# Routed experts of a transformer kernel: inner rows turned by a transposing DMA instead of TensorE, with GpSimd's weight preparation reordered

## The chip, the core and the metric

The kernel runs on one core of a Trainium2 chip. A core has five engines with a queue of instructions each: TensorE (PE, matrix products; PEld is its loading of the stationary operand), VectorE (DVE), ScalarE (ACT), GpSimd (POOL) and SyncE (SP), which issues DMAs. They run side by side and meet only at semaphores. The metric is the device time of one execution in microseconds (us); lower is better.

## The reference

Two layers act on 32 sequences of 128 rows of 256 numbers. Layer 0: attention, then a feed-forward part with 8 experts, of which each row uses two, beside a shared one. Layer 1: a second attention, then a feed-forward part whose hidden width of 1,024 is mixed by two butterfly transforms. The part that matters here:

```python
# layer 0: every row goes to its two best experts
logits = einsum('bsd,de->bse', x, Wr) * SCALE
_, idx = top_k(logits + rb, 2)
h = einsum('bsd,edh->bseh', x, W1) * silu(einsum('bsd,edh->bseh', x, W3))
expert_out = einsum('bseh,ehd->bsed', h, W2)          # d = 256, h = 512
# layer 1: for each of 10 stages of a butterfly over 1,024 features
na  = w[..., 0, 0] * a + w[..., 0, 1] * b              # a, b: features 2**stage apart
nb2 = w[..., 1, 0] * a + w[..., 1, 1] * b
```

## The kernel before

The program has five stages that follow each other: attention with the router, the shared expert with the routing, the routed experts, the second attention, the butterfly part. All of the change lies in the third, the routed experts.

The routing has sorted the rows by expert into xs_d, padded to tiles of 128 rows of one expert; NE = 71 tiles are worked through. For tile t, TensorE turns its rows (`input_rows`, XB), multiplies them with the gate weights (Ge) and the inner weights (Ue), 6 products each, turns the inner rows he (`inner_rows`, HT, 4 transposes in float32) and multiplies them with the output weights (Ye, 12 products). Each operand is kept as two float16 halves (HI, and LO for the rest), so each product is made three times (PARTS).

ACT computes silu of Ge (sg), makes the HI halves of xT and hT; DVE makes the LO halves, the product he and the scaled copy ye of Ye. SP loads tile t + 4 (xe, L1026) and stores ye (ys_d, L1029). The order of every queue is written out by hand: TensorE's in one loop over t, which does HT(t-1), Ge(t), XB(t+1), Ue(t), at some tiles a fold, and Ye(t-1). hT has two buffers, and so have he, Ge, Ue and Ye.

Beside that, GpSimd prepares the last stage's weights. It turns the first 7 stages of both butterflies (within blocks of 128 features) into block-diagonal factors bdiag: 14 factor stages (L1209 to L1216 on bw, each with a load of 1 MB that is issued two stages ahead, L1196). Then it combines the blocks of the down weights wdn over the remaining 3 stages (`between_blocks`, 12 pairs). When that is done (FOLD_AT), TensorE multiplies bdiag into the weights: the bias at tile MID = 43 (`fold_bias`, L1076) and one block a tile in the 16 tiles after it (`fold`, L1070), each copied back by DVE (`folded`, L1134). After 9 of these GpSimd combines the blocks of the up weights wut (12 pairs, up to FOLDED_AT). DVE takes the largest absolute value of wdn, and at tile LATE = 64 that of wut (`largest`, L1142). The rotation of a pair of blocks is four products and two sums:

```python
TT(out=t[0], in0=w(aa), in1=a, op=ALU.mult).then_inc(s_bo, 1)
...
TT(out=a, in0=t[0], in1=t[1], op=ALU.add).then_inc(s_bo, 1)
count[0] += 1
link(TT(out=b, in0=t[2], in1=t[3], op=ALU.add))
```

At the front of the stage GpSimd issues eleven loads that count on s_bl (wut, its bias column, ub, wdn, wl and six small ones, big) and two of bw, and waits for all eleven.

Of the kernel before, what the change touches and what calls it, by code (L numbers as in the profile page):

```python
# [4 lines left out]
F32 = mybir.dt.float32  # L5
# [8 lines left out]
P = 128  # L14
# [42 lines left out]
def build_program(nc, x, ctx_in, Wr, rb, W1, W2, W3, Ws1, Ws2, Ws3, w_cq, b_cq, w_c, b_c, w_q, b_q,  # L57
# [32 lines left out]
    with ctx:  # L90
# [877 lines left out]
        with ExitStack() as ph:  # L968
# [5 lines left out]
            hT = sb("hT", [P, 2, 2, HC, P], F16)  # L974
# [12 lines left out]
            HT = ph.enter_context(nc.psum_tensor("HT", [P, HC, P], F32))  # L987
            Ye = [ph.enter_context(nc.psum_tensor(f"Ye{i}", [P, D], F32)) for i in range(2)]
            XT, Wf, Bf = XB[:, 0:C, :], XB[:, C:2 * C, :].rearrange("p c n -> p (c n)"), XB[:, C, 0:FC]
# [3 lines left out]
            s_hT, s_hTe, s_ye, s_yc = (sem(n) for n in ("s_hT", "s_hTe", "s_ye", "s_yc"))  # L993
# [6 lines left out]
            MID, LATE = 43, 64  # L1000
            s_bw = sems("s_bw", 2)
            with nc.Block() as block:  # L1002
                @block.sync
                def _(sp):
# [11 lines left out]
                    for t in range(-2, NE + 1):  # L1016
# [10 lines left out]
                        if t >= 1:  # L1027
                            sp.wait_ge(s_yc, t)
                            sp.dma_start(ys_d[(t - 1) * P:t * P, :], ye[:, (t - 1) % 2, :]).then_inc(s_yst[(t - 1) % 2], 16)  # L1029
# [4 lines left out]
                def _(pe):  # L1034
                    def input_rows(t):
                        if t < NE:
# [7 lines left out]
                            if MID + 1 < t <= MID + 2 * FC + 2:  # L1044
                                pe.wait_ge(s_bv, t - MID - 1)
# [3 lines left out]

                    def inner_rows(t):  # L1050
                        if t >= 0:
                            pe.wait_ge(s_he, t + 1)
                            if t >= 1:
                                pe.wait_ge(s_hTe, t)
                            for c in range(HC):
                                last = nc.tensor.transpose(HT[:, c, :], he[:, t % 2, c * P:(c + 1) * P], ident[:, :])  # L1056
                            last.then_inc(s_hT, 1)
# [10 lines left out]
                    def fold(i):  # L1068
                        b, w = i % FC, (wut, wdn)[i // FC]
                        nc.tensor.matmul(Wf, bdiag[:, i // FC, b * P:(b + 1) * P], w[:, b, 0:D],  # L1070
                                         start=True, stop=True).then_inc(s_bm, 1)

                    def fold_bias():
                        pe.wait_ge(s_bo, FOLD_AT)
                        for b in range(FC):
# [4 lines left out]
                    before = None  # L1080
                    for t in range(NE + 1):
                        e = pe.value_load(tile_expert[0:1, t:t + 1], min_val=0, max_val=E - 1) if t < NE else None
                        inner_rows(t - 1)
# [872 lines left out]
```

## Time and profile before

| what | value |
|---|---|
| median of 3 runs | 1090.66 us (1089.87 to 1090.72) |
| profiled execution, its own time | 1091.84 us |
| span of the profile | 1090.3 us |
| mean granted clock of TensorE | 0.978 |
| busy share PE / DVE / ACT / POOL | 91% / 67% / 51% / 52% |
| first Ge to last ye in the routed experts | 365.58 to 709.40 us |

All rows come from the one profiled execution; the time before the span's start and after its end is the 1.5 us between 1091.84 and 1090.3. In a timeline each row has the start in us from the span's start, the duration in us, engine, line, operation, what is written and read, the number of instructions merged, and in brackets how long the engine was idle before and what ended that. Matmuls overlap in their pipeline, so a merged row lasts a little beyond the next one's start; starts are the better measure.

### The profile page before, as it was taken

Reading aid. Unit: us, or ns where it says so; the run is one execution under the profiler, and the core shown is the slowest. Engines: PE = TensorE matmul, PEld = TensorE weight load, DVE = VectorE, ACT = ScalarE, POOL = GpSimd, SP = SyncE. Lnnn points to the kernel's source line nnn. Section 1 sums busy time; section 2 is a strip of 40 time slices with the busy share of each in tenths; the row PEclk is TensorE's granted clock in tenths of the full one; section 3 lists DMA queues with packets and bytes.
Section 4 is the critical chain, followed back from the end, with each engine's and each line's share of the span. In section 5 each row is a group of like instructions: output and inputs, shape, how many; then the busy total and the mean of one; then the engine's idle time right before and its main releaser. Section 6 shows DMA issues by size and latency. Waiting matters only on the chain. (4 is left out here: it accounts for less than half of the span.)

```text
span 1090.3 us, 27288 instructions
## 1 busy us (share of the span) xinstructions
PE 991.8 (91%) x9398; PEld 771.0 (71%) x9398; DVE 726.7 (67%) x1700; ACT 551.5 (51%) x1123; POOL 562.8 (52%) x743
## 2 busy tenths in 40 slices
PE   5999999678999799999999999949999987999998
PEld 3666666457888566666666666638888875989897
DVE  6999999757777344444444446469999964565653
ACT  5999999633555233333332223234434425666664
POOL 6777777204766399999970591067666411000000
PEclk9999999979999999999999999969999998999999
DMA  4554444246998745454111112224444211111110
GB/s 139 158 162 156 152 154 138 95 148 222 384 380 276 198 156 180 175 174 136 59 56 52 50 50 70 82 87 126 132 121 131 87 49 50 54 46 50 47 50 29
DMA packets 113819, 137.96 MB, mean 127 GB/s; under 512 B 12352, under 2 KB 102432, under 8 KB 111904
## 3 DMA queue, kind: packets, MB, share of 16 engines
q1 hardware_dynamic: 104464, 101.63, 29.2%
q0 software_dynamic: 9232, 34.67, 9.4%
q8 instruction: 79, 1.29, 0.5%
q14 instruction: 44, 0.36, 0.1%
HBM read 83.96 MB, written 52.30 MB: 125 GB/s over the span
## 5 line engine op out<-in xcount | busy, mean ns | idle before, releaser
L1114 ACT CAST hT<-HT 128x512 f16<-128x512 f32 x71 | 41.5, 585 | 185.8 <-PE HT L1056 185.8
L1063 PE MATMUL Ye<-wm,hT 128*128 x852 | 105.2, 273 | 1.7 <-DVE hT L1148 1.5
L1063 PE MATMUL Ge<-wm,xT 128*128 x426 | 104.6, 382 | 1.0 <-DVE xT L1152 1.0
L1063 PE MATMUL Ue<-wm,xT 128*128 x426 | 104.0, 380 | 0.0
L1063 PEld LDWEIGHTS Ye<-wm,hT 128*128 128x128 f16 x852 | 83.1, 98 | 25.9 <-issue 3.1
L936 POOL DMA_INDIRECT xs_d<-ht,slot x64 | 69.1, 1080 | 59.8 <-DVE slot L852 30.5
L1891 PE MATMUL H<-T6s,wm 128*128 128x256 f16 x768 | 96.1, 276 | 1.4 <-DVE T6s L1827 1.4
L1863 ACT ACTIVATE gf<-H,bup,wdesc 128x256 f32<-128x256 f32 x128 | 71.8, 563 | 50.6 <-DVE g L1832 34.2
L1903 PE MATMUL Y<-wm,g 128*128 128x256 f16 x768 | 93.8, 273 | 1.4 <-DVE g L1832 1.4
L1832 DVE SCALAR_TENSOR_TENSOR g<-gf,g 128x512 f16<-128x512 f32 x64 | 44.3, 692 | 69.1 <-ACT g L1868 69.1
L353 DVE TENSOR_REDUCE nmx<-S 128x8 bf16<-128x1024 f32 x64 | 78.4, 1224 | 10.4 <-PE S L532 7.4
L1891 PEld LDWEIGHTS H<-T6s,wm 128*128 128x128 f16 x768 | 76.0, 99 | 11.8 <-DVE T6s L1827 2.1
L1353 POOL DMA_INDIRECT yg<-ys_d,slot x64 | 64.4, 1006 | 38.4 <-POOLq L1002 21.1
L1903 PEld LDWEIGHTS Y<-wm,g 128*128 128x128 f16 x768 | 75.0, 98 | 10.5 <-DVE g L1832 2.0
L1148 DVE TENSOR_TENSOR hT<-HT,hT 128x512 f16<-128x512 f32 x71 | 49.1, 691 | 46.4 <-ACT hT L1114 46.4
L1771 POOL TENSOR_TENSOR rs<-mv,epsc 128x2 f32<-128x2 f32 x15 | 2.9, 195 | 141.0 <-DVE mv L1795 141.0
L1152 DVE SCALAR_TENSOR_TENSOR xT<-XB,xT 128x256 f16<-128x256 f32 x71 | 30.1, 424 | 66.8 <-ACT xT L1125 66.8
L1119 ACT ACTIVATE sg<-Ge 128x512 f32<-128x512 f32 x71 | 42.4, 597 | 52.9 <-PE Ge L1063 52.9
L431 ACT ACTIVATE pT<-ST 128x1024 f32<-128x1024 f32 x64 | 68.0, 1062 | 1.0 <-PE ST L564 0.9
L1063 PEld LDWEIGHTS Ge<-wm,xT 128*128 128x128 f16 x426 | 41.9, 98 | 35.9 <-issue 2.1
L1063 PEld LDWEIGHTS Ue<-wm,xT 128*128 128x128 f16 x426 | 41.8, 98 | 34.9 <-issue 0.5
L1159 DVE SCALAR_TENSOR_TENSOR he<-Ue,sg 128x512 f32<-128x512 f32 x71 | 49.1, 691 | 18.7 <-PE Ue L1063 18.7
(272 smaller groups left out, 2494.2 us busy)
## 6 DMA issues: line engine op xcount, KB each, us to landing
stage<-in_L_ffn_W_dram SPq DMA_DIRECT2D x24, 512.0 KB, 7.7
xs_d<-zeros SPq DMA_DIRECT2D x36, 256.0 KB, 2.5
ys_d<-ye SPq DMA_DIRECT2D x71, 128.0 KB, 1.7
xe<-xs_d SPq DMA_DIRECT2D x69, 128.0 KB, 2.2
bw<-in_L_ffn_up_weights_dram POOLq DMA_DIRECT2D x7, 1024.0 KB, 6.1
bw<-_L_ffn_down_weights_dram POOLq DMA_DIRECT2D x7, 1024.0 KB, 5.1
xb<-in_x_dram SPq DMA_DIRECT2D x32, 128.0 KB, 2.4
cb<-in_ctx_dram SPq DMA_DIRECT2D x32, 128.0 KB, 2.9
```

The lines of the kernel that those rows point to most:

```text
L353: V.tensor_reduce(nmx[:, h, :, 0:HP2], S[:, :, :, :], AX.X, ALU.max, negate=True).then_inc(s_mx, 1)
L431: A.activation(pT[:, h, :, :, :], ST[:, :, :, :], ACT.Exp, scale=DH ** -0.5).then_inc(s_exp, 1)
L936: nc.gpsimd.indirect_dma_start(out=xs_d[:, :], out_offset=bass.IndirectOffsetOnAxis(ap=slot[:, j, 2 * t + i:2 * t + i + 1], axis=0), in_=h ...
L1063: last = nc.tensor.matmul(bank, left[:, xp, c, :], wm[:, kind, bass.ds(e, 1), wp, c * width:(c + 1) * width], start=i == 0 and c == 0, sto ...
L1119: nc.scalar.activation(sg4[:, t % 2, :], Ge[t % 2][:, :], ACT.Silu, scale=1 / (XS * WS)).then_inc(s_sl4, 1)
L1148: nc.vector.tensor_tensor(hT[:, (t - 1) % 2, LO, :, :], HT[:, :, :], hT[:, (t - 1) % 2, HI, :, :], ALU.subtract).then_inc(s_hTe, 1)
L1159: STT(he[:, t % 2, :], Ue[t % 2][:, :], ES / (XS * WS), sg4[:, t % 2, :], ALU.mult, ALU.mult).then_inc(s_he, 1)
L1353: nc.gpsimd.indirect_dma_start(out=yg[:, p % 2, j, k, :], out_offset=None, in_=ys_d[:, :], in_offset=bass.IndirectOffsetOnAxis(ap=slot[:, ...
L1832: nc.vector.scalar_tensor_tensor(g6[:, k % 2, LO, 2 * q:2 * q + 2, :], gf[:, q, :, :], GS, g6[:, k % 2, HI, 2 * q:2 * q + 2, :], ALU.mult, ...
L1863: nc.scalar.activation(gf[:, q, j, :], H6[b % 4][:, :], ACT.Gelu, bias=bup[:, b:b + 1], scale=wdesc[:, 0:1]).then_inc(s_g6, 1)
L1891: last = nc.tensor.matmul(H6[b % 4][:, :], wup[:, c, wp, b * P:(b + 1) * P], T6s[:, k % 2, xp, c, :, :], start=i == 0 and c == 0, stop=i = ...
L1903: last = nc.tensor.matmul(Y6[j][:, :], g6[:, k % 2, xp, half * FC // 2 + b, j * P:(j + 1) * P], wdp[:, half, wp, b * D:(b + 1) * D], start ...
```

## The change

The inner rows are no longer turned by TensorE. ACT and DVE write the two halves of he untransposed into a new buffer hs; SP then issues one DMA that transposes 128 x 1,024 float16 from hs to hT. Ye is made two tiles after Ge and Ue instead of one, and hT has three buffers. HT's bank of PSUM is used for two fold results (WB), so that two blocks are folded in one tile, in 8 tiles after MID = 47; LATE is 66. GpSimd does one pair of the down blocks after each of the first 12 factor stages instead of all 12 at the end; the loads of wut and wl move from the front to after stages 13 and 14, GpSimd waits for nine small and large loads at the front, and for all eleven after the stages, as the bias fold on TensorE does.

```diff
--- before.py
+++ after.py
@@ -971,7 +971,8 @@
             xT = sb("xT", [P, 2, 2, C, P], F16)
             sg4 = sb("sg4", [P, 2, H])
             he = sb("he", [P, 2, H])
-            hT = sb("hT", [P, 2, 2, HC, P], F16)
+            hs = sb("hs", [P, 2, 2, H], F16)
+            hT = sb("hT", [P, 3, 2, HC, P], F16)
...
-            HT = ph.enter_context(nc.psum_tensor("HT", [P, HC, P], F32))
...
-            XT, Wf, Bf = XB[:, 0:C, :], XB[:, C:2 * C, :].rearrange("p c n -> p (c n)"), XB[:, C, 0:FC]
+            WB = ph.enter_context(nc.psum_tensor("WB", [P, 2, D], F32))
+            XT, Wf, Bf = XB[:, 0:C, :], [WB[:, i, :] for i in range(2)], WB[:, 0, 0:FC]
...
-            s_hT, s_hTe, s_ye, s_yc = (sem(n) for n in ("s_hT", "s_hTe", "s_ye", "s_yc"))
+            s_hT = sems("s_hT", 2)
+            s_ye, s_yc = sem("s_ye"), sem("s_yc")
+            s_hl4, BASE_L = s_ot, NB
...
-            MID, LATE = 43, 64
+            MID, LATE = 47, 66
...
-                    for t in range(-2, NE + 1):
+                    for t in range(-2, NE + 2):
...
@@ -1024,9 +1027,15 @@
                             if t >= 2:
                                 sp.wait_ge(s_xt, t + 1)
                             sp.dma_start(xe[:, t % 4, :], xs_d[(t + 4) * P:(t + 5) * P, :]).then_inc(s_xe[t % 4], 16)
-                        if t >= 1:
-                            sp.wait_ge(s_yc, t)
-                            sp.dma_start(ys_d[(t - 1) * P:t * P, :], ye[:, (t - 1) % 2, :]).then_inc(s_yst[(t - 1) % 2], 16)
+                        if 0 <= t < NE:
+                            sp.wait_ge(s_hl4, BASE_L + t + 1)
+                            if t >= 3:
+                                sp.wait_ge(s_ye, t - 2)
+                            sp.dma_start_transpose(hT[:, t % 3, :, :, :].rearrange("p l c n -> p (l c) n"),
+                                                   hs[:, t % 2, :, :].rearrange("p l n -> p (l n)")).then_inc(s_hT[t % 2], 16)
+                        if t >= 2:
+                            sp.wait_ge(s_yc, t - 1)
+                            sp.dma_start(ys_d[(t - 2) * P:(t - 1) * P, :], ye[:, t % 2, :]).then_inc(s_yst[t % 2], 16)
...
-                            if MID + 1 < t <= MID + 2 * FC + 2:
-                                pe.wait_ge(s_bv, t - MID - 1)
...
-                    def inner_rows(t):
-                        if t >= 0:
-                            pe.wait_ge(s_he, t + 1)
-                            if t >= 1:
-                                pe.wait_ge(s_hTe, t)
-                            for c in range(HC):
-                                last = nc.tensor.transpose(HT[:, c, :], he[:, t % 2, c * P:(c + 1) * P], ident[:, :])
-                            last.then_inc(s_hT, 1)
...
-                        nc.tensor.matmul(Wf, bdiag[:, i // FC, b * P:(b + 1) * P], w[:, b, 0:D],
+                        nc.tensor.matmul(Wf[i % 2], bdiag[:, i // FC, b * P:(b + 1) * P], w[:, b, 0:D],
...
                     def fold_bias():
                         pe.wait_ge(s_bo, FOLD_AT)
+                        pe.wait_ge(s_bl, 16 * 11)
...
-                    before = None
-                    for t in range(NE + 1):
-                        e = pe.value_load(tile_expert[0:1, t:t + 1], min_val=0, max_val=E - 1) if t < NE else None
-                        inner_rows(t - 1)
+                    experts = {}
+                    for t in range(NE + 2):
                         if t < NE:
+                            e = experts[t] = pe.value_load(tile_expert[0:1, t:t + 1], min_val=0, max_val=E - 1)
...
-                        if MID <= t <= MID + 2 * FC:
-                            pe.wait_ge(s_xte, t + 2)
-                            if t == MID:
-                                fold_bias()
-                            else:
-                                fold(t - MID - 1)
-                        if t >= 1:
-                            pe.wait_ge(s_hTe, t)
-                            if t >= 3:
-                                pe.wait_ge(s_yc, t - 2)
-                            product(Ye[(t - 1) % 2][:, :], hT[:, (t - 1) % 2, :, :, :], 2, before, HC, D).then_inc(s_ye, 1)
-                        before = e
+                        if t == MID:
+                            fold_bias()
+                        if MID < t <= MID + FC:
+                            k = 2 * (t - MID - 1)
+                            pe.wait_ge(s_bv, 1 + k)
+                            fold(k)
+                            fold(k + 1)
+                        if t >= 2:
+                            pe.wait_ge(s_hT[t % 2], 16 * (t // 2))
+                            if t >= 4:
+                                pe.wait_ge(s_yc, t - 3)
+                            product(Ye[t % 2][:, :], hT[:, (t - 2) % 3, :, :, :], 2, experts.pop(t - 2), HC, D).then_inc(s_ye, 1)
...
-                            act.wait_ge(s_hT, t)
+                            act.wait_ge(s_he, t)
                             if t >= 3:
-                                act.wait_ge(s_ye, t - 2)
-                            nc.scalar.copy(hT[:, (t - 1) % 2, HI, :, :], HT[:, :, :]).then_inc(s_hh4, 1)
+                                act.wait_ge(s_hT[(t - 1) % 2], 16 * ((t - 1) // 2))
+                            nc.scalar.copy(hs[:, (t - 1) % 2, HI, :], he[:, (t - 1) % 2, :]).then_inc(s_hh4, 1)
...
-                        dve.wait_ge(s_bm, FC + i + 1)
-                        nc.vector.tensor_copy(w[:, b, 0:D], Wf).then_inc(s_bv, 1)
+                        dve.wait_ge(s_bm, FC + i // 2 * 2 + 2)
+                        nc.vector.tensor_copy(w[:, b, 0:D], Wf[i % 2]).then_inc(s_bv, 1)
...
-                    for t in range(-1, NE + 1):
-                        if t >= 1:
+                    for t in range(-1, NE + 2):
+                        if 1 <= t <= NE:
                             dve.wait_ge(s_hh4, t)
-                            nc.vector.tensor_tensor(hT[:, (t - 1) % 2, LO, :, :], HT[:, :, :], hT[:, (t - 1) % 2, HI, :, :],
-                                                    ALU.subtract).then_inc(s_hTe, 1)
+                            nc.vector.tensor_tensor(hs[:, (t - 1) % 2, LO, :], he[:, (t - 1) % 2, :], hs[:, (t - 1) % 2, HI, :],
+                                                    ALU.subtract).then_inc(s_hl4, 1)
...
-                                dve.wait_ge(s_hT, t - 1)
+                                dve.wait_ge(s_hh4, t - 1)
...
-                        if MID < t <= MID + 2 * FC:
-                            folded(t - MID - 1)
-                        if t >= 1:
-                            dve.wait_ge(s_ye, t)
-                            if t >= 3:
-                                dve.wait_ge(s_yst[(t - 1) % 2], 16 * ((t - 1) // 2))
-                            nc.vector.tensor_scalar(ye[:, (t - 1) % 2, :], Ye[(t - 1) % 2][:, :], 1 / (ES * WS), None,
+                        if MID < t <= MID + FC:
+                            folded(2 * (t - MID - 1))
+                            folded(2 * (t - MID - 1) + 1)
+                        if t >= 2:
+                            dve.wait_ge(s_ye, t - 1)
+                            if t >= 4:
+                                dve.wait_ge(s_yst[t % 2], 16 * (t // 2 - 1))
+                            nc.vector.tensor_scalar(ye[:, t % 2, :], Ye[t % 2][:, :], 1 / (ES * WS), None,
                                                     ALU.mult).then_inc(s_yc, 1)
-                        if t == MID + 2 * FC:
+                        if t == MID + FC:
                             largest(1, wdn)
...
-                    pool.dma_start(wut[:, :, 0:D], WexpT.rearrange("(c p) d -> p c d", p=P)).then_inc(s_bl, 16)
                     pool.dma_start(wut[:, :, D], cols(b_exp), allow_slow_non_contiguous=True).then_inc(s_bl, 16)
                     pool.dma_start(ub[:, :], cols(up_bias), allow_slow_non_contiguous=True).then_inc(s_bl, 16)
                     pool.dma_start(wdn[:, :, :], W_con.rearrange("(c p) d -> p c d", p=P)).then_inc(s_bl, 16)
-                    pool.dma_start(wl[:, :, :], WlT.rearrange("(c p) d -> p c d", p=P)).then_inc(s_bl, 16)
...
-                    def between_blocks(mat, width, j, i):
+                    def between_blocks(mat, width, j, i, q):
 
                         st = 2 ** i
-                        for q in range(FC // 2):
-                            a = q // st * 2 * st + q % st
-                            rotate(mat[:, a, :], mat[:, a + st, :],
-                                   lambda f: big[:, j, i, q, f:f + 1].broadcast_to([P, width]), j == 1,
-                                   [bt4[:, x, 0:width] for x in range(4)])
+                        a = q // st * 2 * st + q % st
+                        rotate(mat[:, a, :], mat[:, a + st, :],
+                               lambda f: big[:, j, i, q, f:f + 1].broadcast_to([P, width]), j == 1,
+                               [bt4[:, x, 0:width] for x in range(4)])
+
+                    down_pairs = [(i, q) for i in reversed(range(3)) for q in range(FC // 2)]
 
                     load(0)
                     load(1)
-                    pool.wait_ge(s_bl, 16 * 11)
+                    pool.wait_ge(s_bl, 16 * 9)
...
                         if n + 2 < len(plan):
                             load(n + 2)
-                    for i in reversed(range(3)):
-                        between_blocks(wdn, D, 1, i)
+                        if n < len(down_pairs):
+                            between_blocks(wdn, D, 1, *down_pairs[n])
+                        elif n == len(down_pairs):
+                            pool.dma_start(wut[:, :, 0:D], WexpT.rearrange("(c p) d -> p c d", p=P)).then_inc(s_bl, 16)
+                        else:
+                            pool.dma_start(wl[:, :, :], WlT.rearrange("(c p) d -> p c d", p=P)).then_inc(s_bl, 16)
+                    pool.wait_ge(s_bl, 16 * 11)
                     assert count[0] == FOLD_AT, count
                     pool.wait_ge(s_bv, FC + 1)
...
-                        between_blocks(wut, D + 1, 0, i)
+                        for q in range(FC // 2):
+                            between_blocks(wut, D + 1, 0, i, q)
```

## Rows read from the trace of the kernel before

**Rows 1.** The page, part 1: busy time, share of the span, instructions.
```profile
PE 991.8 (91%) x9398; PEld 771.0 (71%) x9398; DVE 726.7 (67%) x1700; ACT 551.5 (51%) x1123; POOL 562.8 (52%) x743
```

**Rows 2.** Busy us (count) of PE, PEld, DVE, ACT, POOL; clock; DMA share; GB/s.
```profile
372.00:562.00 190.00, 190.00 (x1251) 126.42 (x1250) 93.22 (x167) 60.97 (x126) 175.73 (x168) 1.00 0.44 147
```

**Rows 3.** Timeline of TensorE, one steady tile.
```profile
403.04 0.60 PE L1056 MATMUL HT<-ident,he 128*128 128x128 f32 x4
403.48 1.46 PE L1063 MATMUL Ge<-wm,xT 128*128 x6
...
404.99 1.46 PE L1063 MATMUL Ue<-wm,xT 128*128 x6
406.29 1.47 PE L1063 MATMUL Ye<-wm,hT 128*128 x12
407.60 0.60 PE L1056 MATMUL HT<-ident,he 128*128 128x128 f32 x4
```

**Rows 4.** Timeline of TensorE, the first two tiles.
```profile
368.37 1.87 PE L1063 MATMUL Ue<-wm,xT 128*128 x6
371.09 0.66 PE L1056 MATMUL HT<-ident,he 128*128 128x128 f32 x4 [0.85 <-DVE he L1159]
```

**Rows 5.** Timeline of TensorE, bias fold and a fold.
```profile
566.74 1.92 PE L1076 MATMUL XB<-wut,bdiag 128*128 128x1 f32 x16 [0.87 <-POOL wdn L1216]
568.52 1.47 PE L1063 MATMUL Ye<-wm,hT 128*128 x12
...
573.14 0.70 PE L1070 MATMUL XB<-wut,bdiag 128*128 128x256 f32 x2
573.68 1.47 PE L1063 MATMUL Ye<-wm,hT 128*128 x12
575.10 0.63 PE L1056 MATMUL HT<-ident,he 128*128 128x128 f32 x4
```

**Rows 6.** Timelines of DVE and TensorE, largest weight and tail.
```profile
678.24 2.27 DVE L1142 TENSOR_REDUCE wmax<-wut 128x1 f32<-128x2048 f32 x1
...
707.64 1.73 PE L1063 MATMUL Ye<-wm,hT 128*128 x12 [1.49 <-DVE hT L1148]
...
709.40 0.42 DVE L1169 TENSOR_SCALAR ye<-Ye 128x256 f32<-128x256 f32 x1 [1.91 <-PE Ye L1063]
```

**Rows 7.** Timeline of GpSimd: first load, first product, last bw load, last pair.
```profile
364.65 0.97 POOL L1180 DMA_DIRECT2D wut<-in_L_ffn_W_exp_dram  x1 [10.90 <-POOLq L677]
...
382.14 4.79 POOL L1231 TENSOR_TENSOR bdiag<-ident,ones 128x1024 f32<-128x1024 f32 x2 [7.47 <-DMA big<-_L_ffn_down_weights_dram]
...
502.08 0.57 POOL L1196 DMA_DIRECT2D bw<-_L_ffn_down_weights_dram  x1 [0.30 <-POOL bdiag L1216]
...
565.96 0.64 POOL L1216 TENSOR_TENSOR wdn<-bt 128x256 f32<-128x256 f32 x1
```

**Rows 8.** Groups of instructions, the cast of the inner rows on ACT.
```profile
L1114 ACT CAST hT<-HT 128x512 f16<-128x512 f32 x71 | 41.5, 585 | 185.8 <-PE HT L1056 185.8
```

**Rows 9.** Timeline of DVE, one steady tile: he and ye.
```profile
406.54 0.69 DVE L1159 SCALAR_TENSOR_TENSOR he<-Ue,sg 128x512 f32<-128x512 f32 x1 [0.24 <-PE Ue L1063]
407.80 0.42 DVE L1169 TENSOR_SCALAR ye<-Ye 128x256 f32<-128x256 f32 x1 [0.56 <-PE Ye L1063]
```

**Rows 10.** DMA issues: count, KB each, median us from issue to landing.
```profile
ys_d<-ye SPq DMA_DIRECT2D x71, 128.0 KB, 1.7
...
bw<-_L_ffn_down_weights_dram POOLq DMA_DIRECT2D x7, 1024.0 KB, 5.1
...
acc_d<-ao SPq DMA_DIRECT2D x16, 256.0 KB, 5.5
...
out_dram<-o SPq DMA_DIRECT2D x16, 256.0 KB, 3.0
```

**Rows 11.** DMA traffic from 369 to 373.5 us.
```profile
DMA packets 580, 1.20 MB, mean 266 GB/s; under 512 B 112, under 2 KB 353, under 8 KB 579
```

**Rows 12.** DMA issues from 399 to 400 us.
```profile
ys_d<-ye SPq DMA_DIRECT2D x1, 128.0 KB, 5.5
```

## The prediction

> **What bounds the kernel now.** I read the page first: TensorE is busy for 91% of the span, no other engine for more than 67% [rows 1]. That is an average over five stages, so I then took the stretch in which the routed experts run: there TensorE is busy in all of the 190 us shown, at a granted clock of 1.00, which is the upper of its two levels (2.4 GHz), and GpSimd for 175.73 us [rows 2]. TensorE's timeline shows one tile: HT (4 transposes), Ge, XB, Ue, Ye with no gap. HT starts at 403.04 and again at 407.60, so a tile costs 4.56 us, of which HT takes 0.44 (to 403.48), Ge with XB 1.51, Ue 1.30 and Ye 1.31 [rows 3]. DVE and ACT wait for TensorE in every tile. So in this stage TensorE's queue is the path, and whatever leaves that queue is worth its full time as long as nothing else ends later. Three places differ: the first two tiles [rows 4], the tiles with folds [rows 5], and a tail in which TensorE waits for the last inner rows [rows 6]. GpSimd's chain (14 factor stages, then 12 block pairs) ends at 565.96 + 0.64 = 566.60 and holds the bias fold up for 0.87 us [rows 5, 7].
>
> **The change, part by part.**
>
> *HT leaves TensorE.* 71 x 0.44 = 31 us go [rows 3]. A tile then costs 1.51 + 1.30 + 1.31 = 4.12 us. The split into two halves stays, one half on ACT and one on DVE, and reads SBUF instead of PSUM. I cost that at nothing: ACT is idle for 185.8 us before its 71 casts, 2.6 a tile, which is the cover [rows 8]; if ACT were full, each cast would cost its 0.59.
>
> *The transposing DMA.* It is new, so its time from issue to landing, L, is the unknown. How large may it be? Count from the end of Ue(t). DVE starts he 0.25 later and takes 0.69; then it evicts ye(t-2), which needs Ye(t-2) 1.31 after Ue, starts 0.20 after that and takes 0.42: done at 1.93 [rows 9]. ACT's half is ready before. DVE's low half, as wide as he, ends at 2.63. SP issues at once, since the load and the store ahead of it in its queue wait for things long done; behind it stand the next store and load, which are needed two tiles later or more. Ye(t) comes two tiles after Ue(t), at 8.24. So L up to 5.6 us is hidden. Beyond that the loop closes: Ye(t), ye, low half, DMA, then Ye(t+2). Two tiles take about 2.6 + L, one takes half of that; at L = 6.5 it is the 4.56 of today.
>
> The nearest rows are plain DMAs by SP: 256 KB out of SBUF take 3.0 us for the output and 5.5 for acc_d beside heavy weight loads, 128 KB take 1.7 [rows 10]. Low bound 1.7. High bound: if the 1,024 columns are turned as eight blocks of 128 x 128, each at the price of a whole small transfer, 8 x 1.7 = 13.6. I take 3.0, since issuer, source and size are those of the store of the output.
>
> The Trainium skill ("VectorE: DVE Perf Modes", section The three transpose paths) gives 1309 ns for one 128 x 128 two-byte block through the DMA's crossbar; eight in a row would be an estimated 10.5 us, and by that this change loses (second rival). No trace here has such a DMA.
>
> *The start.* Today Ge(1) waits for he(0) through HT at 371.09. Without HT it follows Ue(0), which ends at 368.37 + 1.87 = 370.24 [rows 4]. Tile 1 has no Ye any more, so Ge(2) comes at 370.3 + 2.81 = 373.1, and Ge(t) at 373.1 + 4.12 (t - 2). Ue(47) then ends at 373.1 + 45 x 4.12 + 2.81 = 561.3.
>
> *GpSimd's order and the loads.* The mixing changes the order of the chain and not its length. Two loads of 1 MB leave the front. The DMAs moved 266 GB/s there [rows 11], so 2 MB are 7.9 us, and GpSimd began at 382.14 after a wait of 7.47 us for the last small load [rows 7]: now 374.2. Bounds: 372.8, if the wait and two issues of 0.97 are saved; 380.2, if only the issues are. The wut load put into the chain costs 0.30 + 0.57, as bw's [rows 7]. End of the chain: 566.60 - 7.9 + 0.87 = 559.6. But the bias fold now also waits for wl, which is issued only after the last stage: 0.3 us, then 5.1 to its landing, as a bw load [rows 10]: 565.0. TensorE arrives at 561.3, so it stands there for 3.7 us (2.3 to 9.7 with the bounds), where it stood for 0.87. This has a good side: up to 3.7 us of DMA stalls ahead of tile 47 cost nothing more.
>
> *Folds two a tile.* A fold costs 0.54 to the start of Ye, and the Ye behind it takes 1.42 instead of 1.31 [rows 5]: 0.65 a tile, 16 tiles, 10.4 us. A pair costs 0.54 + 0.54 + 0.11 = 1.19 if the second has no overlap with the first (0.97 if it streams at once), at most 1.30; eight are 9.5. DVE's second copy lies beside Ye.
>
> *The largest weight (LATE).* DVE's reduction of 2.27 us [rows 6] stood ahead of the low half of hT, which the next Ye wanted at once. Now that half has two tiles to go, and xT's low half, next in DVE's order, would end at 1.93 + 2.27 + 0.69 + 0.42 = 5.3 after Ue, while the Ge that reads it starts at 5.4: nothing. At t = 65 six loads of 256 KB go ahead of a transpose in SP's queue; I leave 1 us for that.
>
> **The sum.** Bias fold at 565.0, Ye(45) 1.78 later [rows 5], Ge(48) at 568.1; eight tiles of 4.12 + 1.19 give Ge(56) at 610.6; 15 tiles of 4.12, the last without XB (0.22), give 672.2, and 673.2 with the 1 us for t = 65. That is the start of Ye(69); Ue(70) ended at 671.9, the low half ends at 674.5, the DMA lands at 677.5, and from the start of Ye(70) to its eviction it is 1.76 as today (707.64 to 709.40) [rows 6]: 679.3 where today it is 709.40. That is 30 us less; the other stages are untouched. Profiled execution: 1091.8 - 30 = 1061.8. It lies 1.2 us above the median of the runs, 1090.66, so the median becomes 1060.6. Contention in the first tiles may exceed the 3.7 us that are free; I add 1 and say **1062 us**.
>
> **The rivals.**
>
> *Contention takes part of it back.* In a microsecond in which a bw load was landing, ys_d took 5.5 us instead of 1.7 [rows 10, 12]. Nearly 4 on top of L = 3.0 is 6.9, some 1.3 over what is hidden. For it: 14 such loads, and the first transposes fall among the loads of the front. Against it: with a block pair between stages the loads stand about 13 us apart, and one of 5.1 us meets one transpose or two. Fourteen times 1.3 are 18 us, of which 3.7 are free: 1076. An L of 6.0 throughout gives 4.30 a tile, 0.18 x 62 tiles without folds less the 3.7: 1069. So 1066 to 1086.
>
> *The transposing DMA is the bound, and the kernel is slower.* From L = 6.5 on each tile costs more than today. With L = 7.2 it is 4.90, and 62 tiles without folds cost 0.78 more, 48 us, less 3.7: 1106. With the eight blocks in a row, L = 13.6, a tile costs 8.1, 4.0 more in 71 tiles, less some 13 us that folds and tile 47 cover: about 1330. For it: no row shows a DMA that turns anything, so the distance to the plain store is a guess. Against it: 256 KB in 4.12 us are 64 GB/s where these engines moved 266 [rows 11]. By the Trainium skill's 1.31 us a block the time would be an estimated 1220.
>
> *It cancels.* L falls at 6.4 to 6.6 and the stage runs at today's pace: about 1090. Only a narrow strip of L does that.
>
> **How the numbers follow.** Forecast (1055 to 1066): 0.60. Part given back (1066 to 1086): 0.19. Cancels: 0.03. Slower: 0.18. The 0.60 rests on both rows of 256 KB lying below 5.6. The low end takes the shortest stand at tile 47, pairs at 0.97 and nothing at t = 65, and 2 us for steps not seen; the high end of the forecast takes the longest stand. A change of under 0.2% (2.2 us) can't be told from none here. Faster 0.79, same 0.03, slower 0.18. The range for 8 in 10 is the first two cases, 1055 to 1086.
>
> **What the profile after would show.** Right: starts of Ge 4.12 us apart outside the folds; the transposing DMA landing in under 5.6 us; TensorE waiting for a load or for GpSimd some 4 us at tile 47; the last ye near 680. Wrong: TensorE waiting for the DMA ahead of Ye in most tiles, or a pace above 4.3. A pair of folds above 1.30, or 10 us of standing at tile 47, would move the sum by a few us only.

## The result, and the profile after

The changed kernel is slower by half a per cent, not faster: its median is 1096.76 us (1090.89 to 1102.13 in 27 runs) against 1091.16 for the kernel before on the same chip (1089.44 to 1094.48 in 27 runs). The ratio is 1.0053, with a 95% interval of 1.0040 to 1.0066. The forecast was 1062, with a range up to 1086. The profiled execution of the changed kernel has a span of 1096.0 us, 5.7 more than before, and a mean granted clock of 0.968 where it was 0.978.

The page of the changed kernel, busy time and groups of instructions, answers to [rows 1, 8]. The column after the bar is busy us, mean ns of one, then the idle time ahead of the group and what ended most of it.

```profile
PE 967.5 (88%) x9114; PEld 742.9 (68%) x9114; DVE 746.6 (68%) x1700; ACT 553.8 (51%) x1123; POOL 581.6 (53%) x743
...
L1061 PE MATMUL Ye<-wm,hT 128*128 x852 | 110.9, 281 | 30.4 <-DMA hT<-hs 30.4
...
L1112 ACT CAST hs<-he 128x512 f16<-128x512 f32 x71 | 43.9, 618 | 123.2 <-DVE he L1157 91.5
...
L1146 DVE TENSOR_TENSOR hs<-he,hs 128x512 f16<-128x512 f32 x71 | 73.7, 1038 | 2.4 <-ACT hs L1112 2.4
```

Three things stand in it. TensorE is busy for 24 us less, so HT did leave its queue, but it now waits 30.4 us ahead of Ye for the transposing DMA. The DVE half of the split takes 1,038 ns in the mean, where an undisturbed one takes 681. And GpSimd is busy for 19 us longer (562.8 in [rows 1]) with the same 743 instructions.

TensorE's timeline of the changed kernel shows the three kinds of tile: the first Ye and a later one that wait, a steady tile, and the bias fold with the first pair of folds. It answers to [rows 3 to 5].

```profile
371.93 1.47 PE L1061 MATMUL Ge<-wm,xT 128*128 x6
...
382.02 2.74 PE L1061 MATMUL Ye<-wm,hT 128*128 x12 [7.11 <-DMA hT<-hs]
...
388.90 1.46 PE L1061 MATMUL Ge<-wm,xT 128*128 x6
390.19 0.38 PE L1054 MATMUL XB<-ident,xe 128*128 128x128 f32 x2
390.41 1.46 PE L1061 MATMUL Ue<-wm,xT 128*128 x6
391.71 1.47 PE L1061 MATMUL Ye<-wm,hT 128*128 x12
393.02 1.46 PE L1061 MATMUL Ge<-wm,xT 128*128 x6
...
399.26 2.74 PE L1061 MATMUL Ye<-wm,hT 128*128 x12 [3.28 <-DMA hT<-hs]
...
597.91 1.46 PE L1061 MATMUL Ge<-wm,xT 128*128 x6
...
600.72 1.84 PE L1075 MATMUL WB<-wut,bdiag 128*128 128x1 f32 x16
602.42 1.47 PE L1061 MATMUL Ye<-wm,hT 128*128 x12
603.73 1.46 PE L1061 MATMUL Ge<-wm,xT 128*128 x6
...
606.54 1.03 PE L1068 MATMUL WB<-wut,bdiag 128*128 128x256 f32 x4
607.40 1.47 PE L1061 MATMUL Ye<-wm,hT 128*128 x12
608.71 1.46 PE L1061 MATMUL Ge<-wm,xT 128*128 x6
```

Read the starts of Ge. 388.90 to 393.02 is 4.12 us, the forecast pace to the hundredth. But from 371.93 (tile 2) to 597.91 (tile 47) there are 45 tiles, and 45 x 4.12 is 185.4 where 225.98 went by: 40.6 us are lost on the way, 35.6 of them in the 12 tiles whose Ye waits for the DMA, and the rest in the tiles right behind these and in losses of under 0.8 us in five others. The bias fold then waits for nothing (no bracket at 600.72), since TensorE comes so late. A tile with a pair of folds takes 4.98 (603.73 to 608.71), so a pair costs 0.86.

The chain of waits grouped by engine, in the same stage (364 to 720 us), columns: total us, times, longest.

```profile
ACT hs L1112 <- DVE he L1157: 91.5, 60, 4.3
...
ACT hs L1112 <- DMA hT<-hs: 31.7, 11, 7.7
PE Ye L1061 <- DMA hT<-hs: 30.4, 15, 7.1
```

TensorE waits ahead of Ye in 15 tiles only, but for 2.0 us each. ACT's wait for the same DMA is the two-slot hs: the cast of tile t can't start while the transpose of tile t - 2 still reads its slot.

The DMA view of the changed kernel: the first two rows are the window 368 to 386 us, the next two 380 to 580, the last 620 to 700, after all of GpSimd's loads. The last number is the median from issue to landing; it answers to [rows 10].

```profile
bw<-in_L_ffn_up_weights_dram POOLq DMA_DIRECT2D x2, 1024.0 KB, 8.2
...
hT<-hs SPq DMA_TRANSPOSE x2, 9.7
...
bw<-_L_ffn_down_weights_dram POOLq DMA_DIRECT2D x7, 1024.0 KB, 6.7
...
hT<-hs SPq DMA_TRANSPOSE x42, 4.4
...
hT<-hs SPq DMA_TRANSPOSE x18, 3.1
```

Undisturbed, a transpose of 128 x 1,024 lands after 3.05 us. Of the 43 of tiles 2 to 44, 13 take 5.7 to 8.7 us, each of them beside a load of 1 MB; others that meet only a part of one take 3.0 to 5.5. The first two, among the loads of the front, take 10.6 and 8.7, and of the 8.7 SP spends 6.5 on the issue itself, which takes it 1.24 undisturbed. The loads pay too: the median of bw for the down weights is 6.7 where it was 5.1 [rows 10].

What a count of bytes leaves out stands in the packets: first the kernel before, then the changed one, whole executions; last the changed kernel from 372 to 562 us, with the busy share of the DMA engines and their GB/s at the end of the line, which answers to [rows 2].

```profile
DMA packets 113819, 137.96 MB, mean 127 GB/s; under 512 B 12352, under 2 KB 102432, under 8 KB 111904
...
DMA packets 188795, 156.56 MB, mean 143 GB/s; under 512 B 87328, under 2 KB 177408, under 8 KB 186880
...
372.00:562.00 190.00, 165.58 (x986) 99.13 (x986) 99.99 (x152) 56.62 (x115) 180.17 (x163) 0.96 0.82 184
```

There are 74,976 more packets under 512 B, 1,056 for each of the 71 transposes; 1,024 of them have 256 B, where a store of 256 KB for the output is moved in 256 packets of 1,024 B. In the stretch shown the rate rises by a quarter, from 147 to 184 GB/s, but the busy share of the DMA engines from 0.44 to 0.82. No run changes the size of the packets, so that they are the reason is not shown.

Last, DVE and GpSimd side by side in the changed kernel. First DVE's timeline:

```profile
427.30 0.42 DVE L1168 TENSOR_SCALAR ye<-Ye 128x256 f32<-128x256 f32 x1 [3.39 <-DMA ys_d<-ye]
427.64 1.98 DVE L1146 TENSOR_TENSOR hs<-he,hs 128x512 f16<-128x512 f32 x1
429.54 0.41 DVE L1150 SCALAR_TENSOR_TENSOR xT<-XB,xT 128x256 f16<-128x256 f32 x1
...
566.99 5.18 DVE L1146 TENSOR_TENSOR hs<-he,hs 128x512 f16<-128x512 f32 x1
```

and GpSimd's:

```profile
426.07 1.57 POOL L1207 TENSOR_TENSOR bt<-bw,bdiag 128x512 f32<-128x512 f32 x1
427.59 1.47 POOL L1208 TENSOR_TENSOR by<-bw,bdiag 128x512 f32<-128x512 f32 x1
429.03 2.03 POOL L1210 TENSOR_TENSOR by<-bw,bdiag 128x512 f32<-128x512 f32 x1
...
566.41 1.80 POOL L1207 TENSOR_TENSOR bt<-bw,bdiag 128x512 f32<-128x512 f32 x1
568.18 1.75 POOL L1208 TENSOR_TENSOR by<-bw,bdiag 128x512 f32<-128x512 f32 x1
569.89 1.72 POOL L1210 TENSOR_TENSOR by<-bw,bdiag 128x512 f32<-128x512 f32 x1
571.69 1.61 POOL L1211 TENSOR_TENSOR bdiag<-bt 128x512 f32<-128x512 f32 x1
```

DVE's subtraction starts at 427.64, just behind a GpSimd product (427.59). It ends at 429.62, and that is 0.55 after this product's end (429.06). The product behind it, which started at 429.03, is the longer one: 2.03 instead of 1.47. The same at 566.99, only that there it lasts through three products and ends at 572.17, 0.55 after the third. Of the 71 subtractions, 35 take over 0.8 us, and each of the 35 ends 0.54 to 0.62 us after the end of a GpSimd instruction. The two engines hold each other up: DVE stands until a GpSimd instruction, or a row of them, has ended, and the GpSimd instruction that starts at that moment is longer by about the time that DVE then needs (0.56 us in the first case).

The Trainium skill ("SBUF — State Buffer", section Who interferes with whom) states this pair: "A DVE instruction with two SBUF inputs contends with a GpSimd instruction that reads SBUF". By the same page's section Summary: rules for kernel authors, the one that issues second is blocked altogether until the first has finished. The trace agrees that DVE is held (1,038 ns in the mean against 681), but at 566.99 it stood through two more products that started after it.

### The profile page after: what moved, and what is told of

Its sections match the earlier page's. It is cut to its first block and busy times, and to the rows that moved or that the text cites. A ratio compares the mean times of both kernels' runs of the same rounds, so it can differ in the third digit from the quotient of the medians.

```text
span 1096.0 us, 26800 instructions
## 1 busy us (share of the span) xinstructions
PE 967.5 (88%) x9114; PEld 742.9 (68%) x9114; DVE 746.6 (68%) x1700; ACT 553.8 (51%) x1123; POOL 581.6 (53%) x743
## 3 DMA queue, kind: packets, MB, share of 16 engines
q1 hardware_dynamic: 179440, 120.25, 40.6%
## 5 line engine op out<-in xcount | busy, mean ns | idle before, releaser
L1061 PE MATMUL Ye<-wm,hT 128*128 x852 | 110.9, 281 | 30.4 <-DMA hT<-hs 30.4
L1061 PE MATMUL Ge<-wm,xT 128*128 x426 | 108.5, 393 | 4.5 <-issue 3.1
L1112 ACT CAST hs<-he 128x512 f16<-128x512 f32 x71 | 43.9, 618 | 123.2 <-DVE he L1157 91.5
L1168 DVE TENSOR_SCALAR ye<-Ye 128x256 f32<-128x256 f32 x71 | 30.1, 424 | 77.2 <-PE Ye L1061 73.8
L1907 PEld LDWEIGHTS Y<-wm,g 128*128 128x128 f16 x768 | 75.0, 98 | 10.5 <-DVE g L1836 2.0
L1146 DVE TENSOR_TENSOR hs<-he,hs 128x512 f16<-128x512 f32 x71 | 73.7, 1038 | 2.4 <-ACT hs L1112 2.4
L1061 PEld LDWEIGHTS Ge<-wm,xT 128*128 128x128 f16 x426 | 42.8, 100 | 46.4 <-issue 14.3
```

The source lines that it names most:

```text
L1061: last = nc.tensor.matmul(bank, left[:, xp, c, :], wm[:, kind, bass.ds(e, 1), wp, c * width:(c + 1) * width], start=i == 0 and c == 0, sto ...
L1112: nc.scalar.copy(hs[:, (t - 1) % 2, HI, :], he[:, (t - 1) % 2, :]).then_inc(s_hh4, 1)
L1146: nc.vector.tensor_tensor(hs[:, (t - 1) % 2, LO, :], he[:, (t - 1) % 2, :], hs[:, (t - 1) % 2, HI, :], ALU.subtract).then_inc(s_hl4, 1)
L1907: last = nc.tensor.matmul(Y6[j][:, :], g6[:, k % 2, xp, half * FC // 2 + b, j * P:(j + 1) * P], wdp[:, half, wp, b * D:(b + 1) * D], start ...
```

## The experiments

After the profile two causes stood. **Theory A:** the loads of 1 MB that land beside a transpose make it late. **Theory B:** the subtraction, with both operands in SBUF since the change, is held up by GpSimd and makes the DMA's issue late. Both end in the same wait of Ye. Ratios are to the kernel before on the same chip, with their 95% intervals; the changed kernel's is 1.0053.

**No loads behind the first two** (e1_noload: 12 of the 14 loads are left out, so GpSimd computes with factors that are not the reference's).

```diff
-                        pool.wait_ge(s_bw[n % 2], 16 * (n // 2 + 1))
+                        pool.wait_ge(s_bw[n % 2], 16)
...
-                        if n + 2 < len(plan):
-                            load(n + 2)
```

> GpSimd loads its factors for the first two stages only and computes the other twelve with the same numbers, so twelve loads of 1 MB are left out (the butterfly weights are then not the reference's); all arithmetic, waits and the other loads stay. Theory A (the transposing DMA is late when a 1 MB load lands beside it): of the 40 us that were lost ahead of tile 47 only those at the front stay, some 10 to 15, and the time falls by 20 to 30 us, to 1066 to 1076. Theory B (the DVE subtraction that makes the low half from two SBUF operands is late because GpSimd computes): less than 8 us are gained, 1088 or more, and Ge still comes later than 4.12 us in most of the tiles 3 to 47.

Measured: 1078.39 us, 0.9867 (0.9844 to 0.9891), 2 us above the range for theory A and far below that for B. The pace is 4.12 in nearly all tiles, though the subtraction is as late as before (1,056 ns in the mean). The front still loses 8 us (12.06 in one tile), and TensorE stands at tile 47, whose period is 11.98, as GpSimd's chain ends at 569.0 and wl lands at 577.8. So the loads cost 18 us (20 by the ratios), net of this stand, and a late subtraction beside a short transpose costs nearly nothing.

**he written back into PSUM, so that the subtraction has one SBUF operand** (e2_psum). Ue's own bank takes he, and the next Ue waits for both halves.

```diff
-                                pe.wait_ge(s_he, t - 1)
+                                pe.wait_ge(s_hl4, BASE_L + t - 1)
...
-                            nc.vector.tensor_tensor(hs[:, (t - 1) % 2, LO, :], he[:, (t - 1) % 2, :], hs[:, (t - 1) % 2, HI, :],
+                            nc.vector.tensor_tensor(hs[:, (t - 1) % 2, LO, :], Ue[(t - 1) % 2][:, :], hs[:, (t - 1) % 2, HI, :],
...
-                            STT(he[:, t % 2, :], Ue[t % 2][:, :], ES / (XS * WS), sg4[:, t % 2, :],
+                            STT(Ue[t % 2][:, :], Ue[t % 2][:, :], ES / (XS * WS), sg4[:, t % 2, :],
```

> The product he is written back into its bank of PSUM, so the subtraction on DVE reads one operand from PSUM and one from SBUF, as before the change; DMAs and loads are untouched. Theory B: the subtraction takes 0.69 us in every tile and 20 to 35 us come back, 1062 to 1076. Theory A: the subtraction is short too, but only 0.3 to 1.5 us of cover come back in a tile, and the DMA still lands 6 to 8 us after its issue beside a load: 4 to 12 us, 1084 to 1092.

Measured: 1084.97 us, 0.9942 (0.9921 to 0.9963). The group of this line in e2_psum, least, median and greatest ns of one:

```profile
L1145 DVE TENSOR_TENSOR hs<-Ue,hs x71: 678/680/692, 372.0 to 694.8; 128x512 f16<-128x512 f32 x71
```

Not one of the 71 is late, and GpSimd's products of this stage are back at 175.2 us (189.3 in the changed kernel, 175.7 before). The time is in the range for theory A: ten of the tiles 5 to 42 still take 4.7 to 8.0, as transposes beside a load are still late. Yet 12 us have come back. So both causes are real: 18 us and 12 us.

**Both together** (e6_noload_psum: the edits of e1 and of e2).

> Ye two tiles later as in the change; the product in PSUM, and GpSimd's factors loaded for the first two stages only (twelve loads of 1 MB left out, so the butterfly weights are not the reference's). If late DMAs and the late subtraction together are the whole loss, Ge comes every 4.12 us from tile 5 to 47, some 9 us are lost at the front and 3 beside the six loads of 256 KB near the end: 1064 to 1069. If something else holds TensorE too, the pace stays above 4.3 and the time at 1072 or more.

Measured: 1072.25 us, 0.9808 (0.9790 to 0.9826), 24.5 below the changed kernel, less than the 30 of the two added; that some waits have both causes would explain it, but no run separates this. It is a miss: the time is just over the 1072 that stood for something else holding TensorE, though the pace is 4.12 in all but a few tiles. What stands above that pace: the front (13.16 and 5.66), the loads of wut and wl (6.69 and 6.29) and the loads at t = 65 (7.69 and 5.11).

**Ye a tile later** (e3_lag3: three tiles after Ue; three slots of hs, four of hT). This takes nothing away; it hides more.

```diff
-            hs = sb("hs", [P, 2, 2, H], F16)
-            hT = sb("hT", [P, 3, 2, HC, P], F16)
+            hs = sb("hs", [P, 3, 2, H], F16)
+            hT = sb("hT", [P, 4, 2, HC, P], F16)
...
-                            product(Ye[t % 2][:, :], hT[:, (t - 2) % 3, :, :, :], 2, experts.pop(t - 2), HC, D).then_inc(s_ye, 1)
+                            product(Ye[(t - 3) % 2][:, :], hT[:, (t - 3) % 4, :, :, :], 2, experts.pop(t - 3), HC, D).then_inc(s_ye, 1)
```

> Ye is made three tiles after Ge instead of two, with one more buffer for hs and for hT; loads and the subtraction are untouched. Both theories say that lateness is what costs, whichever its source: some 4.1 us more are hidden, so nearly all waits of TensorE ahead of Ye go but those of the front, 1062 to 1070. If instead the rate of the DMAs, or TensorE's own pace, is the limit, the time stays at 1090 or more.

Measured: 1078.58 us, 0.9867 (0.9840 to 0.9893): missed by 9. TensorE's timeline of e3_lag3 at the bias fold says where the rest went:

```profile
562.15 1.46 PE L1061 MATMUL Ge<-wm,xT 128*128 x6
...
563.66 1.46 PE L1061 MATMUL Ue<-wm,xT 128*128 x6
585.10 3.55 PE L1075 MATMUL WB<-wut,bdiag 128*128 128x1 f32 x16 [19.98 <-DMA wl<-in_L_xattn_W_l_dram]
588.51 2.72 PE L1061 MATMUL Ye<-wm,hT 128*128 x12
591.02 2.75 PE L1061 MATMUL Ge<-wm,xT 128*128 x6
```

TensorE comes to tile 47 at 562.15, with each tile from 8 to 46 at 4.12 or 4.13; the loss of the front is all that is left of 40.6 us (562.15 is 189.9 behind tile 2; one tile without Ye, 2.97, and 44 of 4.12 are 184.3). Then it stands for 20 us: GpSimd, held up by the subtractions, ends its chain at 578.5 and wl lands at 585.0. The gain turned into a wait for GpSimd, and after it the clock is at its lower level (1.2 GHz): Ye 2.72 us instead of 1.47.

**A tile later, and he in PSUM** (e4_both: the edits of e3 and of e2).

> The product in PSUM and Ye three tiles later, together. Theory A: like the three tiles alone, within 3 us. Theory B: 3 us or more below them, since a late subtraction also holds up the next product on DVE. Either way 1060 to 1068, below the kernel before.

Measured: 1066.35 us, 0.9795 (0.9740 to 0.9849), 12 below e3, as theory B said. GpSimd's chain now ends at 559.8, where the prediction had 559.6, and TensorE's stand in e4_both is near the one forecast (3.7). That is in part luck, as TensorE comes at 564.2 (forecast 561.3) and wl lands at 568.8 (forecast 565.0), both some 3 us late:

```profile
568.93 3.44 PE L1074 MATMUL WB<-wut,bdiag 128*128 128x1 f32 x16 [4.77 <-DMA wl<-in_L_xattn_W_l_dram]
```

**The bias fold three tiles later** (e5_mid50: e4 with these two numbers).

```diff
-            MID, LATE = 47, 66
+            MID, LATE = 50, 67
```

> The product in PSUM, Ye three tiles later, and the bias fold at tile 50 (LATE 67) instead of 47 (66). If the wait at tile 47 in the kernel without this edit (TensorE 4.8 us idle until wl lands, then products at the lower clock: 7.7 us over the 5.8 that tile 47 takes elsewhere) is only a matter of where the fold stands, it goes: 1057 to 1061. If GpSimd's chain is the bound of the stage, the wait moves along to tile 50 and the time stays at 1065 or more.

Measured: 1061.25 us (1058.78 to 1072.69 in 6 runs), 0.9748 (0.9708 to 0.9788): the fastest, 30 us below the kernel before. Four of the runs lie at 1058.8 to 1061.3, two at 1071 to 1073; why was not followed. TensorE's timeline of e5_mid50 at its bias fold shows no bracket:

```profile
575.76 1.46 PE L1060 MATMUL Ue<-wm,xT 128*128 x6
577.05 1.84 PE L1074 MATMUL WB<-wut,bdiag 128*128 128x1 f32 x16
578.75 1.47 PE L1060 MATMUL Ye<-wm,hT 128*128 x12
```

Nearly all that is left is one tile at the front, 7.87 instead of 4.12.

**GpSimd's old order beside the new DMA** (e7_oldorder: wut and wl at the front again, the 12 pairs behind the 14 stages).

```diff
-                        if n < len(down_pairs):
-                            between_blocks(wdn, D, 1, *down_pairs[n])
...
+                    for i, q in down_pairs:
+                        between_blocks(wdn, D, 1, i, q)
```

> The changed kernel with GpSimd's order of before: all 12 block pairs behind the 14 stages, wut and wl loaded at the front, so that the loads stand 10 us apart instead of 14 and two more stand at the front. If contention is what costs and spreading helped, 1102 to 1112 (5 to 8 us more at the front, and loads that meet two transposes each). If the order of GpSimd's work is worth nothing, 1094 to 1100.

Measured: 1108.09 us, 1.0151 (1.0130 to 1.0172). One tile of the front takes 18.22, with a transpose of 16.2 us. From tile 28 on, where no load is left but GpSimd's pairs run (530 to 578 us), each tile takes 4.12 until the bias fold, although the subtractions of tiles 28 to 36 take 0.74 to 1.10 us. So the new order and places of the loads are worth 11 us here, some 6 of them at the front, where the changed kernel has two loads fewer, and again it is the load that makes the wait.

**GpSimd's new order without the DMA** (e8_no_dma: the kernel before with the mixed pairs and moved loads; MID 44).

> The kernel before, TensorE's transposes kept and one fold a tile, with only GpSimd's new order and load places, and the bias fold at tile 44. Nothing of what is lost should show, as no step of TensorE waits for a DMA here and the subtraction reads PSUM: 1088 to 1092, the 0.87 us of waiting for GpSimd gone. If the new order itself costs (GpSimd's instructions longer, loads colliding with xe), 1094 or more.

Measured: 1091.08 us, 0.9989 (0.9979 to 0.9999). Tiles take 4.56 as before. On its own the reordering neither helps nor harms.

**The loads in quarters** (e9_quarters: four of 256 KB, issued between GpSimd's products; MID 53, LATE 69). If a load of 1 MB makes one transpose late, four small ones apart might make none late.

```diff
+                        for g in parts:
+                            part = slice(g * F // 2, (g + 1) * F // 2)
+                            pool.dma_start(bw[:, n % 2, :, :].rearrange("p k f -> p (k f)")[:, part],
...
-                            load(n + 2)
+                            load(n + 2, [0])
+                            load(n + 2, [1])
```

> The changed kernel (Ye two tiles later, subtraction from SBUF) with each of the last twelve factor loads cut into four of 256 KB, issued at four places of GpSimd's stage; the same bytes. Twelve times three more issues of some 0.6 us make GpSimd's chain 21 us longer, so the bias fold stands at tile 53 and LATE at 69. If a transpose is late because one load holds the DMA engines for 5 us at a stretch, it lands in 4.5 us or less beside a quarter, which is hidden: 1074 to 1082, near the run without the loads. If the bytes moved are what delays it, however they are cut, waits ahead of Ye stay in as many tiles: 1090 or more.

Measured: 1122.03 us (1114.50 to 1129.64), 1.0254 (1.0178 to 1.0330): missed, and on the other side. The transposes came near the expectation, most at 4.2 to 5.4 us and so under the bound of 5.6. But the subtraction got worse, 1,719 ns in the mean. One of it, from DVE's timeline of e9_quarters:

```profile
447.60 4.59 DVE L1146 TENSOR_TENSOR hs<-he,hs 128x512 f16<-128x512 f32 x1
```

and GpSimd's of the same time:

```profile
446.63 1.52 POOL L1209 TENSOR_TENSOR bt<-bw,bdiag 128x512 f32<-128x512 f32 x1
448.09 0.57 POOL L1195 DMA_DIRECT2D bw<-in_L_ffn_up_weights_dram  x1
448.68 1.52 POOL L1212 TENSOR_TENSOR by<-bw,bdiag 128x512 f32<-128x512 f32 x1
450.12 1.52 POOL L1214 TENSOR_TENSOR by<-bw,bdiag 128x512 f32<-128x512 f32 x1
451.93 0.56 POOL L1195 DMA_DIRECT2D bw<-in_L_ffn_up_weights_dram  x1 [0.30 <-POOL by L1214]
```

It stands through three products and the issue of a load between them, and ends at 452.19, 0.55 after the last product (451.64). This comes back in every third tile, some 4 us late each time. That the issues shifted GpSimd's rhythm against the tiles' is a reading of the timelines; no run tries it.

**Quarters, and he in PSUM** (e10_quarters_psum: e9 with the edit of e2).

> The same cut and the product in PSUM besides. With short transfers the cover of 5.6 us is not used up, so a late subtraction should matter little: within 5 us of the quarters alone if the subtraction costs only where a DMA is late as well, 10 us or more below them if it costs by itself.

Measured: 1079.19 us, 0.9882 (0.9831 to 0.9933). Only the subtraction's operand differs from e9, and the kernel is 43 us faster: the group in e10_quarters_psum has 680 ns again.

```profile
L1145 DVE TENSOR_TENSOR hs<-Ue,hs x71: 678/680/692, 371.8 to 688.1; 128x512 f16<-128x512 f32 x71
```

So theory B can cost by itself once the hold is long. Against e2 (1 MB loads, he in PSUM, MID 47) its median is 6 us lower, but the two intervals overlap.

**Quarters in the fastest** (e11_best_quarters: e4 with the quarters, MID 53).

> Ye three tiles later, the product in PSUM, quarters, bias fold at 53, LATE 69. Without the cut this ran in 1061 with a steady 4.12 us a tile, so the cut has nothing left to give there: 1058 to 1064. If GpSimd's longer chain reaches the bias fold or the end of the stage, 1065 or more.

Measured: 1068.30 us, 0.9781 (0.9754 to 0.9807), 7 us above e5 (the intervals overlap), and above the range: the second case, 1065 or more, came. With the lag of three the 1 MB loads cost nothing any more outside the front, while the issues make GpSimd's chain longer (it ends at 589.2), and the bias fold at tile 53 waits for it: that tile takes 13.5 us.

## Why the prediction was wrong

**What was right.** HT's removal and the pace of 4.12; L = 3.0 undisturbed (3.05), with some luck, as it was taken from a store that is moved in a quarter of the packets; the bound of 5.6 us up to which L is hidden; GpSimd's earlier start (375.03, forecast 374.2). The bound can be seen to decide. To each tile's L I add what its subtraction took over 0.68. In 15 of the tiles 2 to 44 the sum is over 5.6, and two tiles later, where their Ye is made, 29.2 us are lost; the other 28 lose 2.6 together.

On the Trainium skill's 1,309 ns a block ("VectorE: DVE Perf Modes", The three transpose paths): eight in a row were an estimated 10.5 us, and this DMA took 3.05, so the measurement decides for 3.05. The rival that had the kernel slower, with L from 6.5 on in each tile, is therefore not what happened, though its sign came true.

**Where the sum went off.** The bias fold was forecast at 565.0 and starts at 600.72: 35.7 us. The pairs of folds cost 0.86 instead of 1.19, which gives 2.6 back over eight. The loads at t = 65 cost 4.0 instead of 1 (periods of 6.86 and 5.42): 3.0. With 0.5 for the rest that is 36.6: the last ye is at 715.89, forecast 679.3, and 6.5 after the 709.40 of before [rows 6].

**The step that failed first is the size of contention,** a term of the sum: "Contention in the first tiles may exceed the 3.7 us that are free; I add 1". The loss ahead of tile 47 measured 40.6 us, the held subtraction included. The rival "Contention takes part of it back" had the mechanism, and mis-sized it twice. Its "Fourteen times 1.3" is 2.1 in the trace, 26.9 us in the 13 tiles whose L alone is over 5.6: L was 5.7 to 8.7 there where 6.9 was assumed, and each slows the other: the loads land in 7.0 and 6.7 us, in 5.9 and 5.7 in e8 with the same order and no transpose. And the front, which it names among its reasons, has no price in it: two transposes of 10.6 and 8.7 us, 8.7 us lost. The removal of 12 loads gives 18 us back. What the prediction held against a bound by the DMA, 64 GB/s beside 266, counted bytes alone: the DMA engines went from a busy share of 0.44 to 0.82.

**The second is a step costed at nothing:** the split "reads SBUF instead of PSUM. I cost that at nothing". The cover named was ACT's idle time. DVE's half wasn't looked at, and it is the one that has a second operand in SBUF and a neighbour who computes all through the stage (175.73 of 190 us, [rows 2]). It made the subtraction 0.36 us longer in the mean, GpSimd's products 13.6 us longer, and the chain end at 574.5 instead of the forecast 559.6. Putting the operand back into PSUM gives 12 us back (e2); with quarters, 43 (e9 against e10).

**The stand at tile 47** of 3.7 us did not come, as TensorE was later than GpSimd. When it was made punctual it came (e3 and e4), until the fold was moved (e5). With the operand in PSUM, one tile more of lag and the fold at tile 50, the kernel runs at 1061.25, where the forecast for the change as it stood was 1062; that the two agree says nothing for the sum, as this is another kernel.

**What stays open.** The loss of some 4 us at the front in e5 was not taken away: that the loads of wdn and bw beside the first transposes make it is read from their times and from e7, where two more loads there gave transposes of 16.2 and 14.3 us; their removal was not tried. Nor is it settled how much of the 40.6 us is the lower clock after a wait: 17.1 us of that stretch are granted the lower level, half the upper one, so it is 8.5 at most, and less where TensorE stood anyway. And why the 27 runs of the changed kernel spread over 11 us, those of before over 5, was not followed.

## What to carry to other kernels

A DMA put between two engines in place of a fast engine's step has to be hidden at its disturbed time, not at its median: find the largest transfers beside it, take two to three times the undisturbed landing, and count how many tiles meet one. When an operand moves from PSUM to SBUF, look at each engine that reads it, and at GpSimd's work beside DVE's. A gain ahead of a joint is worth no more than the slack of the other branch: here the time that the DMA may take, the subtraction's operand and the place of the fold had to be mended together, and each of the first two alone gave back part.

## What the runs showed of the hardware that was not expected

- A DVE subtraction of 128 x 512 with two operands in SBUF takes 0.68 us alone, and up to 5.18 beside GpSimd's products (6.45 in e9); each of the 35 that are held up in the changed kernel ends 0.54 to 0.62 us after the end of a GpSimd instruction; with one operand in PSUM it took 678 to 692 ns in all 71 tiles beside the same products.
- A transposing DMA of 256 KB is moved in 1,024 packets of 256 B. It lands in 3.05 us by itself and in up to 8.7 beside one load of 1 MB (16.2 in the crowded front of e7), and slows such loads, from 5.7 (e8) to 6.7 us.
- After a stand of TensorE of 7.11 us, and again after one of 3.28, the granted clock is at its lower level (0.50, 1.2 GHz; from 382.0 to 384.6 and 399.2 to 401.8 us) and the next Ye takes 2.74 us instead of 1.47: these waits cost over a microsecond more than their length.
